# GRU and expert layer on one core: the first loads moved between queues, the x copy put ahead of the bias sums, the down weights' low parts one a step

## The edit

Four things are changed. W_ih's first half is issued by ScalarE's queue, ahead of the biases, and the second half stays on SyncE's. The initial state comes in one transfer instead of four. The amplitudes and the expert scale are loaded by GpSimd, behind its two constants. VectorE copies the turned x chunk ahead of the bias sums, and TensorE runs three warm-up matmuls instead of five behind the turning of x. And GpSimd makes the three low parts of the down weights in steps 9, 10 and 11, one in each, behind the mixing of the step, instead of all three in step 9 ahead of it.

```diff
@@ block.sync
             load_x(sp, 0, 1)
-            for s in range(KB):
-                sp.dma_start(wih[:, s, :], pairs(w_ih)[:, s, :]).then_inc(ld_wih[s], 16)
+            sp.dma_start(wih[:, 1, :], pairs(w_ih)[:, 1, :]).then_inc(ld_wih[1], 16)
             sp.dma_start(whh[:, :, 0:D], pairs(w_hh)[:, :, 2 * D:3 * D]).then_inc(ld_whh, 16)
@@ block.gpsimd
+            pool.dma_start(amp[:, :, :], amplitudes).then_inc(ld_amp, 16)
+            pool.dma_start(scale_e[:, :], expert_scale.rearrange("(e o) -> e o", o=1)).then_inc(ld_scale, 16)
             pool.wait_ge(bias_ready, 1)
...
-            def lo_down():
+            def lo_down(a):
                 pool.wait_ge(w_hi, len(PIECES) + 2)
-                for a in range(3):
-                    last = pool.tensor_tensor(dlo_w[:, a, :], draw[:, a, :], dhi_w[:, a, :].bitcast(F32), ALU.subtract)
-                last.then_inc(w_lo_pool, 1)
+                pool.tensor_tensor(dlo_w[:, a, :], draw[:, a, :], dhi_w[:, a, :].bitcast(F32), ALU.subtract)\
+                    .then_inc(w_lo_pool, 1)
...
-                    if t == len(LO_POOL_AT):
-                        lo_down()
                     mixing(t - TC - SKEW)
+                    if 0 <= t - len(LO_POOL_AT) < 3:
+                        lo_down(t - len(LO_POOL_AT))
@@ block.scalar
+            act.dma_start(wih[:, 0, :], pairs(w_ih)[:, 0, :]).then_inc(ld_wih[0], 16)
             for name, dst in ((b_ih, bi4), (b_hh, bh4)):
                 act.dma_start(dst[:, :, :], name.rearrange("(g j c) -> j g c", g=3, j=NJ)).then_inc(ld_bias, 16)
-            act.dma_start(amp[:, :, :], amplitudes).then_inc(ld_amp, 16)
-            for j in range(NJ):
-                act.dma_start(h0[Q * j:Q * (j + 1), :], cond[:, FJ * j:FJ * (j + 1)]).then_inc(ld_h0, 16)
-            act.dma_start(scale_e[:, :], expert_scale.rearrange("(e o) -> e o", o=1)).then_inc(ld_scale, 16)
+            act.dma_start(h0[:, :], cond.rearrange("b (j c) -> j b c", j=NJ)).then_inc(ld_h0, 16)
@@ block.tensor
                 if p == 0:
-                    pe.wait_ge(w_lo_pool, len(LO_POOL) + 1)
+                    pe.wait_ge(w_lo_pool, len(LO_POOL) + 3)
...
             turn_x(0, route, 0)
-            keep_warm(5)
+            keep_warm(3)
             x_part(0, [0])
@@ block.vector
+            dve.wait_ge(zeroed, 5)
...
+            keep_x(0)
             dve.wait_ge(ld_bias, 32)
             dve.tensor_copy(bsum[:, HN:HN + FJ], bh4[:, 2, :]).then_inc(bias_step, 1)
...
             dve.wait_ge(bias_step, 3)
-            dve.wait_ge(zeroed, 5)
...
-            keep_x(0)
-            dve.wait_ge(ld_h0, 16 * NJ)
+            dve.wait_ge(ld_h0, 16)
             dve.transpose(hT0[:, :].rearrange("p (s b) -> p s b", s=KB), h0[:, :].rearrange("p (c s) -> p s c", s=KB)).then_inc(hT_ready, 1)
```

More of the change, by code:

```diff
@@ L828, in _ @@
             dve.memset(keys[:, TOPK:8], LOWEST).then_inc(zeroed, 1)
[L830 to L835, removed]
             dve.wait_ge(zeroed, 5)
@@ L848, in keep_x_pair @@
                     .then_inc(x_turned, 1)
+            keep_x(0)
+            dve.wait_ge(ld_bias, 32)
+            dve.tensor_copy(bsum[:, HN:HN + FJ], bh4[:, 2, :]).then_inc(bias_step, 1)
+            dve.tensor_tensor(bsum[:, R:R + 2 * FJ].rearrange("j (g c) -> j g c", g=2),
+                              bi4[:, 0:2, :], bh4[:, 0:2, :], ALU.add).then_inc(bias_step, 1)
+            dve.tensor_copy(bsum[:, IN:IN + FJ], bi4[:, 2, :]).then_inc(bias_step, 1)
+            dve.wait_ge(bias_step, 3)
             def keep_early(n):
```

## What the kernel has to compute

```python
# GRU cell, from h = cond
gi = x @ W_ih + b_ih;  gh = h @ W_hh + b_hh
r, z = sigmoid(i_r + h_r), sigmoid(i_z + h_z)
n = tanh(i_n + r * h_n);  h = (1 - z) * n + z * h
# mixture over xt = all h, H = 256, K = 8, I = 128, E = 128, TOPK = 4
probs = softmax(xt @ w_router);  topk_p, topk_idx = top_k(probs, 4)
basis = silu(xt @ w_gate) * (xt @ w_up)
mix = p / (sum(p) + EPS)             # p = amplitudes[..., 0]**2 + amplitudes[..., 1]**2
mixed = einsum('tek,tki->tei', mix[topk_idx], basis)
down = einsum('tei,ih->teh', mixed, w_down)
out = einsum('teh,te->th', down, topk_p / (sum(topk_p) + EPS) * expert_scale[topk_idx])
out = out + silu(xt @ shared_w_gate) * (xt @ shared_w_up) @ shared_w_down
return x + out
```

## The kernel as it stood

| | |
|---|---|
| median of 3 runs | 143.44 us (142.66 to 143.64) |
| profiled execution: its own time, its span | 142.94 us, 141.1 us |
| TensorE matmul busy | 135.6 us (96%) |
| VectorE busy | 105.0 us (74%) |
| ScalarE, GpSimd busy | 73.2 us (52%), 68.8 us (49%) |
| VectorE scan of a step (line 880), mean of 32 | 436 ns |
| issues at the start | x chunk 0 and b_ih at 0.73 us, b_hh at 1.33, W_ih from 1.46 for 1.04 us (two halves), W_hh at 2.54 and 3.19, initial state from 2.06 for 1.88 us (four transfers) |
| TensorE at the start | bias matmuls (line 552) from 6.61 us, second x part (line 584) from 8.04, first recurrent matmuls (line 620) from 9.37 |

### One profiled run, no edit

The page is one execution under the profiler, slowest core; times in us unless marked ns, Lnnn a source line. Parts: engine busy times, 40 slices in busy tenths (PEclk is TensorE's granted clock), DMA queues, the critical chain, the costliest instruction groups (busy, mean ns, idle before and its releaser), DMA issues.

```text
span 141.1 us, 4043 instructions
## 1 busy us (share of the span) xinstructions
PE 135.6 (96%) x1487; PEld 98.7 (70%) x1487; DVE 105.0 (74%) x387; ACT 73.2 (52%) x246; POOL 68.8 (49%) x125
## 2 busy tenths in 40 slices
PE   7999999999999899999999999999999999999981
PEld 5655677766677567777776777677767776888880
DVE  2227699998779887885888588768885888686661
ACT  0314774668855374565556555555555554442930
POOL 2031165666558655545553555455445544885030
PEclk9999999999999999999999999999999999999999
DMA  3986994000000000000100010000000000010102
GB/s 85 323 253 185 336 349 134 0 7 0 0 5 0 0 0 5 5 0 5 37 0 0 5 37 2 5 2 35 2 5 0 19 23 0 2 37 0 37 5 74
DMA packets 5859, 7.12 MB, mean 50 GB/s; under 512 B 976, under 2 KB 4304, under 8 KB 5840
## 3 DMA queue, kind: packets, MB, share of 16 engines
q1 hardware_dynamic: 5328, 6.82, 14.7%
q10 hardware_dynamic: 512, 0.05, 0.3%
HBM read 5.81 MB, written 1.05 MB: 49 GB/s over the span
## 4 chain that ended last, share of the span: by engine, by line
PE 81%; DVE 13%; ACT 2%; issue 1%; DVEq 0%
PE unit L641 39%; PE gates L620 15%; PE gates L584 6%; PE down L703 5%; PE turned L774 3%; DVE sc_out L880 2%; PE route L653 2%; DVE early L854 2%; DVE wlo L900 2%; ACT sc_add L424 1%; PE route L676 1%; DVE pre L871 1%; DVE hT L887 1%; PE unit L599 1%; DVE m L868 1%
## 5 line engine op out<-in xcount | busy, mean ns | idle before, releaser
L303 POOL CAST hThi<-hT 128x64 fp32r<-128x64 f32 x32 | 10.1, 317 | 50.8 <-DVE hT L887 50.8
L641 PE MATMUL unit<-whi,hThi 128*128 128x512 f32 x80 | 34.5, 431 | 0.4 <-DVE shared L941 0.4
L641 PE MATMUL unit<-wlo,hThi 128*128 128x512 f32 x80 | 31.6, 395 | 0.0
L641 PE MATMUL unit<-whi,hTlo 128*128 128x512 f32 x80 | 31.6, 395 | 0.0
L620 PE MATMUL gates<-whh,hT 128*32 128x192 f32 x512 | 27.4, 332 | 0.7 <-DVE hT L887 0.5
L417 ACT ACTIVATE trz<-gates 128x128 f32<-128x128 f32 x32 | 8.8, 275 | 23.8 <-PE gates L620 23.8
L641 PEld LDWEIGHTS unit<-whi,hThi 128*128 128x128 f32 x80 | 15.3, 192 | 7.2 <-issue 3.7
L620 PEld LDWEIGHTS gates<-whh,hT 128*32 128x32 f32 x512 | 13.4, 109 | 9.6 <-DVE hT L887 3.7
L880 DVE TENSOR_TENSOR_SCAN sc_out<-sc_mul,sc_add 128x128 f32<-128x128 f32 x32 | 14.0, 436 | 7.6 <-ACT sc_add L424 7.2
L641 PEld LDWEIGHTS unit<-wlo,hThi 128*128 128x128 f32 x80 | 15.0, 188 | 3.6
L929 DVE SCALAR_TENSOR_TENSOR p<-th,unit 128x256 f32<-128x256 f32 x40 | 15.8, 409 | 1.5 <-ACT th L445 1.5
(11 more groups left out here) (129 smaller groups left out, 238.3 us busy)
## 6 DMA issues: line engine op xcount, KB each, us to landing
xtok<-in_x_dram SPq DMA_DIRECT2D x8, 128.0 KB, 2.9
wraw<-in_L_ffn_w_gate_dram SPq DMA_DIRECT2D x2, 512.0 KB, 5.3
wraw<-in_L_ffn_w_up_dram SPq DMA_DIRECT2D x2, 512.0 KB, 6.0
out_dram<-ot SPq DMA_DIRECT2D x8, 128.0 KB, 2.1
wih<-in_L_cond_W_ih_dram SPq DMA_DIRECT2D x2, 384.0 KB, 4.2
whh<-in_L_cond_W_hh_dram SPq DMA_DIRECT2D x1, 512.0 KB, 5.8
whh<-in_L_cond_W_hh_dram SPq DMA_DIRECT2D x1, 256.0 KB, 5.1
wraw<-L_ffn_shared_w_gate_dram SPq DMA_DIRECT2D x1, 256.0 KB, 6.8
```

The source lines that it names most:

```text
L641: last = pe.matmul(dst, st[:, p % 3, s, :, :].rearrange("p b t -> p (b t)"), w[:, s, :, cols], start=(s == 0 and n == 0), stop=(s == KB - ...
```

## Timing with the edit

Change in run time: -0.43%.

The changed kernel takes 142.56 us in the median of 12 runs (142.41 to 143.77); the kernel before, timed beside it, 143.26 us (142.65 to 143.88, 12 runs). The ratio is 0.9957 with a 95% interval of [0.9938, 0.9976]: faster by 0.43%, about 0.6 us (0.3 to 0.9 by the interval).

The account below looks back on a forecast made before the run. The prediction took TensorE's own instruction order to bound the kernel where the change acts. It subtracted 0.36 us for the earlier start and counted nothing for the spread low parts: 143.44 - 0.36 = 143.1 us, range 142.0 to 144.0.

Parts of the forecast that it names:

- The x part can start when the copy is done, at 5.46: 0.36 us earlier: Kernel start, TensorE: with W_ih's first half earlier and three warm-ups, the x part and first recurrent step move 0.36 us earlier.
- W_ih's half was put at 5.66 us: Kernel start, before the change: W_ih's first half, issued at 1.46 us and taking 4.2, lands at about 5.66.
- x and the biases may land later for sharing the transfer engines: Kernel start, strongest way to the other side: biases at 6.7 us hold TensorE until 7.2; kernel takes 144.0 us.
- In one transfer it lands earlier: Kernel start: the initial state in one transfer lands earlier than before, which gains nothing by itself.
- The same work meets VectorE in three steps; what one step saves the others can lose. I count nothing: GpSimd's low parts of the down weights, one a step of 0.7 us each: counted nothing, with 0.3 us uncertainty.
- The two warm-ups less: TensorE at the start: two fewer warm-up matmuls of 0.25 us each, counted within the 0.36 us gain.

## Review

### Why the prediction was right in its number and wrong in its reason

The forecast was 143.1 us, 0.36 us less than before, with a range of 142.0 to 144.0. The measured ratio of 0.9957 is a gain of about 0.6 us, on the same side and inside the range. That it fell there was luck: the term that made the forecast brought nothing, and the gain came from a term that the sum put at nothing.

**"The x part can start when the copy is done, at 5.46: 0.36 us earlier": this step failed.** The prediction took W_ih's first half or the five warm-up matmuls for what held the x part, held x's own copy fixed at its end of 5.42 us, and let the first recurrent step move by the same 0.36 us. The copy did not stay at 5.42, and what follows the x part did not move with it. W_ih's half was put at 5.66 us by a median over two transfers of 3.7 and 4.8 us; the first of them, which the x part needs, had landed at about 5.2. It was the warm-ups: in all five traces with five of them the x part began 0.06 or 0.07 us ahead of the end that the profile gives the last one, whether that end came at 5.71 us or at 5.99. With only three of them, and W_ih still behind x on SyncE's queue, W_ih's half landed at 5.0 us (3.5 after its issue at 1.46) and the x part did begin at 5.46; but it took 1.16 us there instead of 0.86, and the bias matmuls began at 6.54 against 6.61. In the changed kernel, with W_ih on a second queue, issued beside x, W_ih's half landed at about 4.1 us, but x's first chunk landed 3.6 us after its issue instead of 2.9, its copy ended at 5.71, and the x part began at 5.76 against 5.82. The recurrent matmuls moved by 0.03 us. With the changes of the start alone the kernel took 143.31 us against 143.09, a ratio of 1.0006 [0.9984, 1.0028]. That x and the biases may land later for sharing the transfer engines was named in the prediction, as the way to a slower kernel; it happened, but only far enough to eat the gain. The Trainium skill, "DMA: Bandwidth & Descriptors", section "Queues, rings and completion order", says that a transfer engine with work in several queues takes turns between them, a packet at a time. The traces fit this, by a small margin: 3.6 us in both with W_ih's first half on the second queue, 2.7 to 3.4 in the six without.

**"In one transfer it lands earlier"**, said of the initial state, missed in the changed kernel too, at no cost: the initial state was transposed at 8.97 us instead of 8.62, still ahead of the recurrent matmuls at 9.34.

**"The same work meets VectorE in three steps; what one step saves the others can lose. I count nothing": this term was mis-sized, and it was the gain.** It stood for GpSimd's three subtractions, spread over three steps instead of one. With the low parts of the down weights spread and nothing else changed the kernel took 142.69 us against 143.09, a ratio of 0.9958 [0.9936, 0.9980], as much as the full change. The premise was even true: VectorE is busy 0.3 us longer in the four steps around them after the change (12.13 against 11.83 us), as the same work stops it more often; a scan of two steps later now takes 0.81 us instead of 0.42. What was missed is that not every stop costs the same.

**The main cause.** The change took GpSimd's work away from two VectorE operations that the expert layer's next product waited behind. Before it, GpSimd ran its three subtractions and the first multiplication of the mixing without a break, 2.12 and 1.15 us. VectorE's sum and scan of that step were stretched beside the subtractions (0.54 and 0.81 us, where 0.27 and 0.42 are usual), and its halving of the state beside the multiplication (0.69 instead of 0.16). After the change the sum meets a subtraction and takes 0.84 us, but GpSimd is done before the scan and 0.8 us before the halving, which have their usual lengths: 0.30 us more, 0.39 and 0.53 less, so the work behind them starts 0.6 us earlier. It is expert-layer work (4.22 us after the transpose of step 9 before, 3.61 after), and with it came VectorE's product that frees a PSUM bank; TensorE, which needs the bank, began the next block of matmuls at 48.43 us before, having waited 0.38 us, and begins it at 47.87 after. That is where 0.46 us of the 0.48 between the two traces came from. Four runs bear on it; the low parts spread alone, above, are the first. With the three subtractions together but behind the mixing, so that the mixing was on time, nothing was won (0.9992 [0.9968, 1.0016], the work behind the halving still at 4.22 us): a mixing on time is not what the gain came from. With the subtractions left together ahead, and only the multiplication beside the halving moved a step on, the halving took 0.16 us, TensorE had no idle time ahead of the next block of matmuls, and 0.26 us of the 0.46 came back in the trace, the rest going to a sum of 0.83 us beside the moved multiplication; by time this run was not told from no change (0.9983 [0.9957, 1.0009]). With the subtractions replaced by fills that occupy GpSimd for as long but read nothing (the low parts are left out), the sum and the scan had their usual lengths, but the halving met the multiplication from its start and took 0.96 us, the work behind it began after 4.08 us, and 0.14 us were won in the trace, none by time (0.9989 [0.9972, 1.0006]): the time that GpSimd is occupied is not the cost, a late product behind VectorE's stops is. The gain by time is 0.3 to 0.9 us; the traces account for 0.46 us of it.

The Trainium skill, "SBUF — State Buffer", section "Who interferes with whom", describes this: a VectorE instruction with two SBUF inputs contends with a GpSimd instruction that reads SBUF, not with one that only writes it, and a `tensor_scalar` in a two-port mode contends with GpSimd in any case; the one that comes second waits for the whole instruction of the other. In which mode the halving ran no trace shows. On the rest they agree: the sum takes 0.28 us beside fills and 0.54 to 0.84 beside subtractions; the two operations ahead of it (`m` and `pre`), which take one input from PSUM, kept their 0.22 us beside subtractions too, and the halving ends 0.06 us behind GpSimd's multiplication (46.66 and 46.60 us in the kernel before, 46.69 and 46.63 with the fills).

**The two warm-ups less** were counted as part of the 0.36 us and gave nothing that can be seen. Of the 34 timed runs of kernels with the new start 4 had a mean granted clock of 0.983 to 0.988, and took 143.77 to 144.93 us; of 96 timed runs with the old start whose clocks were listed none was below 0.994. In the one such run with a profile read, that with the changes of the start alone, the clock went to half after TensorE had stood idle for 0.4 us between 5 and 8 us; but with W_ih's half back on SyncE's queue TensorE stood idle for 0.74 us ahead of 10.12 us and the clock stayed full. So what brings it down stays open, and that the three warm-ups in place of five are to blame was not tried alone.

**What stays open.** With all of the changed kernel but W_ih's first half back behind x on SyncE's queue it took 143.50 us, a ratio of 1.0025 [0.9996, 1.0053] where the changed kernel had 0.9957: so within this start that move is worth about 0.7%. Against the kernel with only the low parts spread (0.9958) the rest of the new start costs as much. In that run W_hh landed at 10.0 us, 1 us later than in the kernel before with the same issue time, after a microsecond with 90 GB/s moved, and TensorE waited 0.74 us for it; why it landed late was not found. Of the parts left, the single transfer of the initial state, the two loads by GpSimd, x's copy ahead of the bias sums and the warm-ups, none was tried alone.

### What to carry to other kernels

Price an auxiliary engine's work by which instruction of the critical engines it stops and what waits behind that one, not by its length. Look in the timeline for an operation of VectorE that is longer than its own median and ends just behind one of GpSimd, and then ask what is late for it. Here it paid to cut 2.12 us of GpSimd subtractions into single instructions, behind work of GpSimd's that was due, though VectorE was busy longer for it. A load moved to a second queue to come earlier can make what was alone in the first one come later (here x's chunk after 3.6 us instead of 2.7 to 3.4); sum both before counting on it.

### What the runs showed of the hardware

- GpSimd fills of 128x768 float32 (0.74 us each) did not slow VectorE's two-input sum (0.28 us) or scan (0.42 us); subtractions of 128x256 (0.7 us each) stretched them to as much as 0.84 and 0.81 us. The `tensor_scalar` of 128x64 stretched from 0.16 to 0.96 us beside a GpSimd multiplication.
- The start varies from trace to trace: step 0 was transposed between 11.99 and 12.35 us in the five profiled kernels whose start was the old one, with nothing changed there. The five warm-ups took 1.05 to 1.27 us and the 16 matmuls of the x part behind them 0.86 to 1.12 us, at full clock; why, was not found. A difference of 0.3 us at the start of two single traces says nothing; the 13.51 us of steps 9 to 13 came out the same to 0.01 us in three kernels.
- TensorE's granted clock fell to 1.2 GHz from about 8.1 to 11.5 us in one run; TensorE was busy throughout that stretch, and had been idle for 0.4 us between 5 and 8 us. Step 0 was transposed 1.5 us later than in the kernel before. In another run 0.74 us of idle time in one piece, ahead of 10.12 us, left the clock at 2.4 GHz.
